# Order and homes of the feed-forward weights, value lag and last turns in a fused attention and feed-forward kernel

### What does this kernel compute?

```python
def attn(x, Wq, Wk, Wv, Wo):                     # x: (8, 4096, 1024)
    q, k, v = x @ Wq, x @ Wk, x @ Wv
    scores = einsum('bsd,btd->bst', q, k)
    scores = where(causal_mask, -max, scores)
    a = softmax(scores * 1024 ** -0.5)
    return einsum('bst,btv->bsv', a, v) @ Wo

def qlora_linear(x, q, scale, bias, la, lb):     # q: (1024, 1024) integers 0..15
    w = (q / 7.5 - 1.0) * repeat(scale, 16, axis=1)
    return x @ w.T + bias + (x @ la.T) @ lb.T

def ffn(h):                                      # six quantized layers
    for blk in range(3):
        y = qlora_linear(h, *layer[2 * blk])
        y = gelu(layernorm(y) * gamma[blk] + beta[blk])      # exact gelu
        h = h + qlora_linear(y, *layer[2 * blk + 1])
    return h

x = x + layernorm(attn(layernorm(x)))
x = x + layernorm(ffn(layernorm(x)))
```

### What was edited?

- The feed-forward weights are prepared in the order 3, 4, 5, 0, 1, 2. Layers 3 to 5 are stored and loaded back as before; layers 0 to 2 are written by VectorE straight into their RK tensors, each after attention has read that tensor for the last time. Their 24 stores and three loads fall away.
- The blocks are prepared at steps 48 + 15q/8 (rounded down) instead of 48 + 2q; the last at step 136 instead of 142.
- The value products of the first stage run three tiles behind (LA) instead of four, and ScalarE's casts of the query and key weights come last in its turn.
- The three bias rows have their own buffers, are loaded at once, and are summed at tiles 26, 28 and 30 instead of after the last tile.
- At a new group of queries, transposes and weighted values come before the scores, not behind them.
- The first two feed-forward inputs are asked for at tile 26 of the SyncE loop (before: tile 28, behind the load of layer 3).
- The last two tiles' transposes move from the turns 2 and 5 of the first linear layer to turn 5 and to turn 1 of its second half; ScalarE's copies move with them, and the first logarithms go to another buffer.

The core of the diff (TensorE's step is cut into functions, whose bodies are as before):

```diff
-LA = 4
+LA = 3
...
-    prep_at = {PS0 + 2 * q: q for q in range(NL * NJ)}
+    prep_at = {PS0 + 15 * q // 8: q for q in range(NL * NJ)}
+
+    LO = [3, 4, 5, 0, 1, 2]
+    STORED = 3 * NJ
+
+    def layer(k):
+        return LO[k // NJ]
+
+    def centred(k):
+        return layer(k) % 2 == 0
+
+    ncen = list(itertools.accumulate((centred(k) for k in range(NL * NJ)), initial=0))
...
-                    if b:
-                        q.wait_ge(v_b1, b)
-                    q.dma_start(out=b1row[:], in_=brow_h[2 * b].broadcast_to([128, 1024])).then_inc(d_b1, 16)
+                    q.dma_start(out=sl(b1row, b, 1024), in_=brow_h[2 * b].broadcast_to([128, 1024])).then_inc(d_b1, 16)
...
-                        q.wait_ge(d_ws[i2], 16 * 4 * (l + 1))
+                        q.wait_ge(d_ws[i2], 16 * 4 * (LO.index(l) + 1))
...
+                        q.wait_ge(v_ws, NL * NJ)
                         for i2 in range(2):
-                            q.wait_ge(d_ws[i2], 16 * 4 * NL)
+                            q.wait_ge(d_ws[i2], 16 * STORED // 2)
...
-                    if n >= 16 and n % 4 == 0:
-                        load_w(n // 4 - 4, n)
-                    if n == NT - 4:
+                    if n == NT - 6:
                         load_h(0, 0)
                         load_h(0, 1)
+                    if n == NT - 4:
+                        load_w(3, n)
...
-                    g.dma_start(out=wfs[k], in_=wbf[k % 2][:]).then_inc(d_ws[k % 2], 16)
-
-                def load_lab(l):
+                    g.dma_start(out=wfs[layer(k) * NJ + k % NJ], in_=wbf[k % 2][:]).then_inc(d_ws[k % 2], 16)
...
-                        if k and h:
+                        if k and h and k <= STORED:
...
                 for s in range(NSTEP):
+                    behind = new_group(s) and s > 0
                     if new_group(s):
+                        queries(s)
+                    if s < NK and not behind:
+                        scores(s)
+                        if short_next(s):
                     if 0 <= s - LT < NK:
+                        turn_p(s - LT)
                     if 0 <= s - LV < NK:
+                        weighted(s - LV)
+                    if behind:
+                        scores(s)
+                        if short_next(s):
                     if s in prep_at:
+                        low_rank(prep_at[s])
...
+                def weights_there(l):
+                    if l < 3:
+                        t.wait_ge(v_ws, NJ * (LO.index(l) + 1))
+                    else:
+                        t.wait_ge(d_wl[l], 16)
...
-                        if g == 0 and b == 0 and e == 0:
-
-                            if m == 2:
-                                turn(NT - 2)
-                            if m == 5:
-                                turn(NT - 1)
+                        if g == 0 and b == 0 and (e, m) == (0, 5):
+                            turn(NT - 2)
+                        if g == 0 and b == 0 and (e, m) == (1, 1):
+                            turn(NT - 1)
...
-                    if tt >= NT and tt - NT < 3:
-                        b = tt - NT
-                        v.wait_ge(d_b1, 16 * (b + 1))
-                        v.tensor_reduce(out=bsum[:, b:b + 1], in_=b1row[:], axis=AX.X, op=ALU.add,
+                    if tt in (26, 28, 30):
+                        b = (tt - 26) // 2
+                        v.wait_ge(d_b1, 48)
+                        v.tensor_reduce(out=bsum[:, b:b + 1], in_=sl(b1row, b, 1024), axis=AX.X, op=ALU.add,
                                         negate=True).then_inc(v_b1, 1)
...
+                def weight_home(k, h):
+                    if k < STORED:
+                        return wbf[k % 2][:, h * 512:(h + 1) * 512]
+                    j = k % NJ
+                    return W[layer(k)][:, j * 1024 + h * 512:j * 1024 + (h + 1) * 512]
+
+                def home_free(k):
+                    if k < STORED:
+                        if k >= 2:
+                            v.wait_ge(d_ws[k % 2], 16 * (k // 2))
+                    else:
+
+                        v.wait_ge(p_av, final[15 + 4 * layer(k)] + 1)
...
-                                if k >= 2 and h == 0:
-                                    v.wait_ge(d_ws[k % 2], 16 * (k // 2))
-                                v.scalar_tensor_tensor(out=wbf[k % 2][:, h * 512:(h + 1) * 512], in0=th,
+                                if h == 0:
+                                    home_free(k)
...
-                    if 5 <= tt < 21:
-                        cast_qk(tt - 5)
...
+                    if 5 <= tt < 21:
+                        cast_qk(tt - 5)
...
+                    if s - 6 in ends_at and ends_at[s - 6] < NT - 2:
+                        take_x2(ends_at[s - 6])
...
-                    if k == 0:
...
+                    logs = xtD[:, 0:512] if k == 0 else lnv[:]
+                    if k == 1:
...
+                    if k == 0:
+                        take_x2(NT - 1)
...
+                            if (g, b, m) == (0, 0, 5):
+                                take_x2(NT - 2)
```

More of the change, by code:

```diff
@@ L6 @@
 from contextlib import ExitStack
+import itertools
 F32 = mybir.dt.float32
@@ L269, in build @@
             [("SR", 9 * 512, F32)])
-        wst, b1pad, b1row, gTA, gTB, qT, pr, ptr, x2n = views(
-            [("wst", 4096, F32)], [("b1pad", 2048, F32), ("b1row", 1024, F32)], [("gTA", 4096, BF16), ("gTB", 4096, BF16)],
+        wst, b1row, gTA, gTB, qT, pr, ptr, x2n = views(
+            [("wst", 4096, F32)], [("b1row", 3072, F32)], [("gTA", 4096, BF16), ("gTB", 4096, BF16)],
             [("qT", 4096, BF16), ("pr", 2048, BF16), ("ptr", 1024, BF16), ("x2n", 1024, BF16)])
@@ L474, in load_q @@
                 def load_q(k, h):
-                    l, j = divmod(k, NJ)
+                    l, j = layer(k), k % NJ
                     g.dma_start(out=sl(qwt, h, 512), in_=qwT_h[l, j * 128:(j + 1) * 128, h * 512:(h + 1) * 512]
@@ L485, in store_w, with load_lab @@
                     g.wait_ge(v_ws, k + 1)
-                    g.dma_start(out=wfs[k], in_=wbf[k % 2][:]).then_inc(d_ws[k % 2], 16)
-                def load_lab(l):
+                    g.dma_start(out=wfs[layer(k) * NJ + k % NJ], in_=wbf[k % 2][:]).then_inc(d_ws[k % 2], 16)
+                def load_lab(p):
+                    l = LO[p]
                     for h in range(2):
-                        p0 = 64 * (l % 2) + 32 * h
-                        g.dma_start(out=lab[p0:p0 + R, 0:1024], in_=la_h[l]).then_inc(d_lab[l % 2], 16)
+                        p0 = 64 * (p % 2) + 32 * h
+                        g.dma_start(out=lab[p0:p0 + R, 0:1024], in_=la_h[l]).then_inc(d_lab[p % 2], 16)
                         g.dma_start(out=lab[p0:p0 + R, 1024:1536],
-                                    in_=lbT_h[l][:, h * 512:(h + 1) * 512]).then_inc(d_lab[l % 2], 16)
+                                    in_=lbT_h[l][:, h * 512:(h + 1) * 512]).then_inc(d_lab[p % 2], 16)
                 g.wait_ge(p_av, final[NS - 2] + 1)
@@ L507, in _ @@
                             k3, h3 = divmod(u - 3, 2)
-                            if (k3 // NJ) % 2:
+                            if not centred(k3):
                                 g.wait_ge(v_pq, pq_lw[k3, h3] + 1)
@@ L512, in _ @@
                             else:
-                                g.wait_ge(v_cen, 8 * (k3 // 16) + k3 % NJ + 1)
+                                g.wait_ge(v_cen, ncen[k3] + 1)
                         g.wait_ge(d_qw[h], 16 * (k + 1))
@@ L653, in _, with queries @@
                 t.wait_ge(a_vp, NT)
+                def queries(s):
+                    c = grp(tile_of[s])
+                    t.wait_ge(v_pq, pq_m[NJ - 1, 1] + 1)
+                    for m in range(NJ):
+                        bank = pq(pq_qp[c, m])
+                        for j in range(NJ):
+                            mm = t.matmul(bank, lhsT=wt(MM, j, m), rhs=xnT(c, j),
+                                          start=(j == 0), stop=(j == NJ - 1))
+                        mm.then_inc(p_pq, 1)
@@ new lines, in scores @@
+                def scores(s):
+                    n, c, w = tile_of[s], chunk_of[s], width[s]
+                    i = tile(n)
+                    bank = pq(pq_qk[s])
+                    t.wait_ge(v_pq, (pq_qs[n, 1] if short(n) else pq_qp[i // 4, NJ - 1]) + 1)
+                    for m in range(NJ):
+                        mm = t.matmul(bank[:, 0:w * 128],
+                                      lhsT=(sl(qS, m, 128) if short(n) else
+                                            qT[:, m * 512 + (i % 4) * 128:m * 512 + (i % 4 + 1) * 128]),
+                                      rhs=RK[c][:, m * 512:m * 512 + w * 128],
+                                      start=(m == 0), stop=(m == NJ - 1))
+                        if m == 0 and c == i // 4:
+                            t.matmul(bank[:, (w - 1) * 128:w * 128], lhsT=ident[:], rhs=maskn[:],
+                                     start=False, stop=False)
```

(119 more changed lines are left out.)

8 lines of the change are left out of this document (removed).

### Where does the old version spend its time?

How to read it: one execution, slowest core, us unless ns; L and a number is a source line. 1 busy time by engine, 2 the same in 40 slices (tenths; PEclk the granted TensorE clock), 3 DMA queues, 4 the chain that set the end, 5 groups by cost and what they waited for, 6 DMA issues and landing times.

```text
span 1678.1 us, 29169 instructions; the slowest of 8 cores (1666.4 to 1678.1 us)
## 1 busy us (share of the span) xinstructions
PE 1578.8 (94%) x8816; PEld 765.7 (46%) x8816; DVE 995.6 (59%) x1817; ACT 818.1 (49%) x1405; POOL 612.7 (37%) x716
## 2 busy tenths in 40 slices
PE   5999989999999989999987999999999999899997
PEld 2444445555554444444443444444444444444444
DVE  1775533536775766668674653953666643954658
ACT  4571404535453543535375554554555554644545
POOL 0000000003786867778642353043341443143440
PEclk9999999999999999999998999999999999999999
DMA  8682200215675785777767100420006000240004
GB/s 252 189 260 56 89 25 1 77 51 144 200 222 186 212 254 165 218 221 224 223 203 230 43 26 1 147 80 1 26 26 201 1 26 0 84 143 1 26 22 155
DMA packets 71670, 197.75 MB, mean 118 GB/s; under 512 B 15072, under 2 KB 15456, under 8 KB 71520
## 3 DMA queue, kind: packets, MB, share of 16 engines
q1 hardware_dynamic: 40416, 114.95, 21.1%
q0 software_dynamic: 26496, 64.16, 13.4%
q10 hardware_dynamic: 4608, 16.78, 3.3%
HBM read 142.46 MB, written 54.53 MB: 117 GB/s over the span
## 4 chain that ended last, share of the span: by engine, by line
PE 60%; DVE 13%; DMA 11%; issue 8%; POOL 4%; ACT 3%; DVEq 1%; SPq 0%; ACTq 0%; POOLq 0%
PE PQf L763 11%; DMA sct<-scT 6%; PE AV L706 6%; PE PQf L786 6%; PE AV L763 6%; PE AV L635 5%; PE PQf L670 4%; PE AV L670 3%; PE AV L786 3%; PE AV L661 2%; PE PQf L661 2%; PE AV L745 2%; POOL tw L521 2%; DVE xr L1034 2%; PE PQf L587 2%
## 5 line engine op out<-in xcount | busy, mean ns | idle before, releaser
L706 PE MATMUL AV<-RK,ptr 128*128 128x512 bf16 x1056 | 252.5, 380 | 1.9 <-ACT xr L1230 1.8
L548 POOL TENSOR_TENSOR gTA<-yA 128x512 bf16<-128x512 f32 x96 | 101.6, 1061 | 336.9 <-ACT yA L1195 336.9
L476 POOL DMA_DIRECT2D qwt<-qwT x96 | 58.1, 605 | 399.9 <-PE AV L706 399.9
L1222 ACT COPY ptr<-PT 128x512 bf16<-128x512 bf16 (+3 forms) x144 | 78.6, 546 | 247.2 <-PE PT L695 247.1
L548 POOL TENSOR_TENSOR gTB<-xr 128x512 bf16<-128x512 f32 x96 | 121.6, 1277 | 94.2 <-DVE xr L1025 94.2
L706 PEld LDWEIGHTS AV<-RK,ptr 128*128 128x128 bf16 x1056 | 97.4, 98 | 95.1 <-issue 4.2
L521 POOL TENSOR_TENSOR tw<-tw,sct 128x512 f32<-128x512 f32 x96 | 123.8, 1290 | 44.7 <-DMA sct<-scT 39.1
L763 PE MATMUL PQf<-hTbA,RK 128*128 128x512 bf16 x512 | 123.8, 389 | 5.1 <-DMA hTbA<-h0s 5.1
L670 PE MATMUL PQf<-RK,qT 128*128 128x512 bf16 (+2 forms) x528 | 122.7, 375 | 5.7 <-DVE qT L919 5.7
L1025 DVE TENSOR_SCALAR xr<-PQf,b1c 128x512 f32<-128x512 f32 x64 | 47.5, 743 | 131.9 <-PE PQf L763 131.9
L763 PE MATMUL PQf<-hTbB,RK 128*128 128x512 bf16 x512 | 120.9, 379 | 0.0
(11 more groups left out here) (194 smaller groups left out, 3066.5 us busy)
## 6 DMA issues: line engine op xcount, KB each, us to landing
qwt<-qwT POOLq DMA_DIRECT2D x96, 256.0 KB, 4.6
sct<-scT POOLq DMA_DIRECT2D x96, 256.0 KB, 5.6
xr<-x ACTq DMA_DIRECT2D x32, 512.0 KB, 5.3
xr<-x SPq DMA_DIRECT2D x32, 512.0 KB, 6.1
x2s<-xr SPq DMA_DIRECT2D x32, 512.0 KB, 5.2
wfs<-wst POOLq DMA_DIRECT2D x48, 256.0 KB, 5.0
RK<-wfs SPq DMA_DIRECT2D x6, 2048.0 KB, 16.7
h0s<-x2nT SPq DMA_DIRECT2D x32, 256.0 KB, 5.3
```

Source lines behind the costliest of these rows:

```text
L548: g.tensor_tensor(out=sl(gT[e], m, 512), in0=ya, in1=ya, op=ALU.mult).then_inc(g_sq, 1)
L706: mm = t.matmul(AV1[:, h * 512:(h + 1) * 512], lhsT=ptr[:, (k % 2) * 512 + b * 128:(k % 2) * 512 + (b + 1) * 128], rhs=val(c, b, h), start ...
L1222: a.copy(out=ptr[:, (k % 2) * 512:(k % 2) * 512 + w * 128], in_=PT[y % 2][:, 0:w * 128]).then_inc(a_pt, 1)
```

### How fast was the old version?

| what | value |
|---|---|
| time, median of 3 runs | 1689.45 us (lowest 1687.76) |
| time of the profiled execution | 1679.69 us |
| its span on the slowest core | 1678.1 us |
| TensorE matmul busy | 1578.8 us, 94% |
| VectorE busy | 995.6 us, 59% |
| ScalarE busy | 818.1 us, 49% |
| GpSimd busy | 612.7 us, 37% |
| DMA | 197.75 MB, mean 118 GB/s |
| granted clock, mean over the cores | 0.987 to 0.990 |

### What did the forecast say?

TensorE was taken to bound the kernel, busy 1578.8 of 1678.1 us, so only its gaps could be won. Terms: 6 + 4 + 10 - 3 = 17 us less, 1672 us, range 1660 to 1688.

### Did it help?

Change in run time: -0.2%.

| | before | changed |
|---|---|---|
| time, median of 16 runs | 1685.06 us | 1681.99 us |
| ratio to the kernel before | 1 | 0.998, 95% interval 0.9973 to 0.9988 |
| span of the profiled execution | 1678.1 us | 1680.3 us |
| DMA | 197.75 MB | 185.16 MB |

A ratio compares the means of those executions in which no die's cores ran at a lowered clock, so it can differ a little from the quotient of the two medians. The change wins 0.2%, some 3 us, where 17 us were forecast. The two profiled executions differ by 2 us the other way: a difference of this size can't be read from one pair of traces, but where the time went can, as the terms are larger.

A forecast was written before the change was run, and what follows sets the result against it.

The forecast's parts named there:

- the denser preparation of weights: In attention, eight blocks in 15 steps instead of 16, first two in adjacent steps: 3 us lost on TensorE.
- the way to a slower time: GpSimd can't keep pace, TensorE waits, 1 us per 48 blocks beyond gains: about 1710 us; slower by over 2%: 0.03.
- The wait for the home of layer 2: Late in attention, VectorE will wait for layer 2's home more often; within the 3 us lost on TensorE.
- Removing the wait in front of attention and shortening the lag: Between first stage and attention, earlier row sums and loads win 5 us, shorter lag at the start perhaps 1.
- Covering the copy of the queries: In attention after a query block, value products put in between cover TensorE's wait for copied queries: 4 us won.
- The way from attention to the feed-forward part: Earlier first input wins 5.1 and 2.4 us, moved turns and earlier end of preparation some 3: 10 us.

The follow-up runs named there:

- the even pace: The changed kernel with blocks prepared every second step again (48 + 2q, last at step 142), all else as changed: 1661.01 us, ratio 0.9878 to the kernel before.
- the pairs alone: The changed kernel with blocks every second step, except each layer's second block kept in the step next to the first: 1681.55 us, ratio 0.9986 to the kernel before.

### Why was the prediction wrong?

**The main cause.** 17 us less were forecast, and 3 us less came. (That the 1682 us of the changed kernel lie inside the forecast's range of 1660 to 1688 says little: the kernel before lies in it too, with 1685.06 us.) The forecast gave the denser preparation of weights (eight blocks in 15 steps of attention instead of 16, the first two of each layer in adjacent steps, here called a pair) a price of 3 us and it cost about 17. With the blocks put back on every second step and all else as changed, the kernel took 0.9878 of the kernel before, against 0.998 with the denser pace; and with only the second block of each layer moved up into the step next to the first, six blocks of 48, it took 0.9986. So two blocks in adjacent steps, at each layer's start, eat what the rest of the change wins. Counted by step, four of the six pairs do so, with about 3 to 7 us each; the first and the fifth cost nothing that lasts. The forecast saw the adjacent blocks and named the mechanism (VectorE stands before its blocks, banks stay full) as the way to a slower time; the step that failed is the size that it put on it, 3 us for TensorE's loss, worked out from no row.

**Why a pair is dear.** A step of TensorE takes about 4 us. GpSimd needs for one block two conversions of 0.63 us, two multiplies of 1.28, four load issues of 0.6 and, for the three layers that are stored, a store issue of 0.6: 6.8 us without any wait (6.2 for the other three layers), and about 8 with its waits for its own loads (53.0 us for 48 blocks in the changed kernel). It may work ahead by three half blocks only, since there are three buffers, so it can't save up for two blocks in 4 us. At the pair looked at most closely, the loads of the next low-rank factors, 2.0 us of issues, stand between both blocks as well; VectorE waited 4.51 and 2.96 us, and TensorE, its four PSUM banks full, 5.01 us, with eight matmuls after it in 3.40 instead of 1.89 us, at a granted clock of 0.57. With GpSimd's multiply cut to 64 of 512 columns, and pace and pairs kept, the loss was gone (ratio 0.9829). That points at GpSimd's time for a block, but not at it alone, as VectorE was busy for 21.6 us less in that run too (284.1 instead of 305.7 us between steps 48 and 142). With the four low-rank issues moved behind the pair, which leaves the arithmetic of both engines as it is, the kernel took 0.9945: a third of the loss came back. VectorE's own slowness doesn't explain the pairs, as it was busy for 300.4 us with them and 299.5 us with the even pace. With the pair in mid-layer the kernel took 0.9924. Each of the two mends a part, not the whole; and the last pair, which has no low-rank loads between its blocks, cost 7.3 us.

The Trainium skill, GPSIMD Engine Reference, section 4.1 Engine selection, gives an elementwise operation with two inputs as about twice slower on GpSimd than on VectorE and one with a single input as running at roughly line rate there, so without that factor. The trace agrees on both: GpSimd's multiply of 128x512 took 1.28 us and VectorE's operation with two inputs of that size 0.69 us; GpSimd's conversion, with one input, took 0.63 us, and VectorE's addition of the row mean, with one input of that size too, 0.66 and 0.75 us (means of its two groups in the changed kernel).

**Why the forecast missed it.** It read the right rows, GpSimd's 39.1 us of waits for scales and 23.0 us for VectorE, and said that GpSimd has little room; but these are totals, and it set the price of a pace 6% denser without laying GpSimd's time for a block beside the distance of two blocks. The room that the 23 us show lies elsewhere: the longest of these waits, 6.20, 6.11 and 8.13 us in the kernel before, come right behind the long steps, where TensorE does a group's queries, and three half buffers can't carry it over to the next pair. The sum of VectorE's waits also misleads as a price. With the even pace VectorE waited 31.4 us for GpSimd between 400 and 860 us, with the pairs alone only 20.6 us, and yet that kernel was 18 us slower. The waits of TensorE, the engine that bounds the kernel, do show it: those for VectorE rose from 13.2 to 24.3 us. At the pair looked at, what counted was that two long waits and the end of a tile came in a row, until the four banks were full. The wait for the home of layer 2 (the RK tensor that it is written into), which the forecast also named, came too and is small: 2.9 us of VectorE, once.

**The mean pace** (15 steps for eight blocks instead of 16) comes out even, once pairs are there: pairs with a mean of 16 took 0.9986, pairs with a mean of 15 took 0.998. The mean of 15 costs 11.7 us up to step 132 (419.7 against 408.0) and gives it back when the last six steps and the end of attention are free of blocks. A mean of 15 without adjacent steps can't be had in whole steps, so it has no run of its own.

**Removing the wait in front of attention and shortening the lag** was put at 6 us; by the first step of attention 3.6 us were won (scores began at 223.6 instead of 227.2 us, median of the cores). The wait itself fell from 5.6 to 1.3 us on the slowest core. Nothing can be put down to the lag: the last matmul of the values started at 207.0 us, before at 206.6, and kernels that don't differ up to there vary by 1.5 us.

**Covering the copy of the queries** was put at 4 us. The wait fell from 5.7 to 0.9 us; in the one query group ahead of the preparation 1.1 us were won. The others can't be told apart from the pairs.

**The way from attention to the feed-forward part** was put at 10 us. From step 142 to the first feed-forward matmul it became 6.6 us shorter (27.6 against 34.2) and the first pass behind it (to the first matmul of the second linear layer) 2.5 us: 9.1 us, right in size. But most of it belongs to the denser pace, which ends at step 136: with the even pace this way was 32.6 us, 1.6 us shorter than before. So the pace paid 5.0 us back here and cost 25.5 us between steps 48 and 142 (452.7 against 427.2).

**What the forecast left out** is a gain. Without the price of the pace its terms add up to 20 us, and with the even pace the kernel was 1.2% or some 20 us faster; that these agree is luck. The way to the feed-forward part gave far less than its 10 us without the pace, and this gain, for which the forecast had no term, filled the gap: with the even pace the stretch from step 48 to 132 was 11.0 us shorter than in the kernel before, and 5.6 us of it lie between steps 92 and 96 (30.8 against 36.4 us; with the denser pace in the kernel before 36.0). The trace of the kernel before shows there the load of layer 0, which the change takes away. Its transfers from 600 to 630 us (last column: us from issue to landing):

```profile
RK<-wfs SPq DMA_DIRECT2D x1, 2048.0 KB, 20.7
...
sct<-scT POOLq DMA_DIRECT2D x5, 256.0 KB, 9.0
```

and GpSimd, VectorE and TensorE of the kernel before at that place:

```profile
624.46 1.25 POOL L521 TENSOR_TENSOR tw<-tw,sct 128x512 f32<-128x512 f32 x1 [4.05 <-DMA sct<-scT]
```

```profile
625.88 0.69 DVE L984 SCALAR_TENSOR_TENSOR tw<-tw,AV 128x512 f32<-128x512 f32 x1 [8.66 <-POOL tw L521]
```

```profile
626.73 0.58 PE L718 MATMUL AV<-lab 32*128 32x512 bf16 x1 [4.73 <-DVE tw L984]
```

Scales land after 9.0 us, over the whole kernel after 5.6. Around this load (from 5 us before it to 20 us behind it) the median is 5.7 to 10.1 us on the eight cores; with the even pace, where the load is absent, 5.0 to 5.9 us at the same step. GpSimd waits 4.05 us, VectorE 8.66, TensorE 4.73. With the layer written in place there is no such load. This is read from the trace and the clock of steps; no run took the load away alone. That all of the 11.0 us come from loads and stores was not tried. The feed-forward part is 47% of the span and not the 44% of the forecast (it starts at 890 of 1678 us); no term hangs on it.

### What carries over to other kernels?

When one engine feeds another through few buffers, compare its time for a unit with the shortest distance between two demands, not with the mean: a rounded schedule such as 15q/8 hides pairs at distance one, and six such pairs, of which four cost anything, took back all that the rest of the change had won. Room seen as idle time counts only where buffers can carry it to the place of need. And a large load that no one waits for still has a price, if small loads on which the chain depends land beside it; here this is read from traces and not from a run of its own.

### What did the runs show of the hardware that was not expected?

- The issue of a load or store from GpSimd keeps that engine for about 0.6 us (0.60 to 0.64 us in the mean, for loads and stores of 256 KB), so five issues take 3.0 us of a stored block's 6.8: nearly as much as its arithmetic of 3.8 us.
- While a 2 MB load was on its way, 256 KB scale loads beside it landed after 5.7 to 10.1 us (medians of the eight cores), at the same step without that load after 5.0 to 5.9 us.
- VectorE's operations took longer beside GpSimd's long multiply: with that multiply at 365 instead of 1332 ns, VectorE's normalization of 128x1024 took 0.86 instead of 0.98 us and its addition of the row mean 0.54 instead of 0.75 us, while its emptying of a score bank stayed at 0.69 us.
- After standing for 5.01 us TensorE did eight matmuls in 3.40 us instead of 1.89, at a granted clock of 0.57, and after 6.14 us it did 16 in 5.33 instead of 3.62 us, at 0.50: part of a stall's price comes after its end.
